# Routing rows to experts: an inverse list, row moves inside the expert stage, and a linear form of a recurrence

## The diff under test

`route`, `experts` and `finish` become one block, `tail`. `mix_and_norm` also stores the normed rows and the residual rows to DRAM (`x_rows`, `h_rows`). Each token's destination is split into a slot and a line. Thirty-two matmuls of one-hot lines against (one-hot slot times token row, one-hot slot times `top_p`) give, for each slot, the token row and the weight of each of its 128 lines. Each slot gathers its rows by that list, and scatters its 128 result rows and its 128 values of `v` to token order. Bias, weighting and `v` are computed on VectorE in the slot, with one of the 32 passes of `count_above` in each of slots 4 to 35. The residual rows and a table `feature_blocks` are read during the slots. The clearing of `sorted_x` goes. The recurrence is written as a three-term linear one (x_{s+2} = drive * x_{s+1} + x_s, with the sign and the factor of i folded into the state), in 26 rounds over spans of 2 outputs, 3 instructions a round, and ratios are taken at the end. Tokens now lie 16 to a partition in the output, and the two features are turned into 192 columns by 12 matmuls of 512 columns against `feature_blocks`. Not shown: the index arithmetic that the old code has too, and the zero rows.

```diff
# mix_and_norm, sync engine: per quad of tiles
+                    sp.wait_ge(dve_done, q * DVE3 + 1 + START)
+                    sp.dma_start(io["h_rows"][here, :].rearrange("(t p) d -> p t d", p=P), H[:, at, :]).then_inc(mem["h_stored"], 16)
+                    sp.wait_ge(xq_kept, q + 1 + START)
+                    sp.dma_start(io["x_rows"][here, 0:D].rearrange("(t p) d -> p t d", p=P), XN2[:, at, :]).then_inc(mem["x_stored"], 16)
+                    sp.dma_start(io["x_rows"][here, D:2 * P].rearrange("(t p) d -> p t d", p=P), XN2[:, at, P:D]).then_inc(mem["x_stored"], 16)
# routing, vector engine, after dest
-                k.chain(dve, dve.tensor_copy(starts[:, :], starts_i[:, :]))
+                dve.tensor_tensor(in_slot[:, :, :], lines[:, 0:SLOTS]..., slot_f[:, :]..., ALU.is_equal).then_inc(slot_ready, 1)
+                dve.tensor_tensor(sends[:, :, 0, :], in_slot[:, :, :], token[:, :]..., ALU.mult).then_inc(slot_ready, 1)
+                for q in range(NQ):
+                    dve.tensor_tensor(in_line[:, at, :], lines[:, :]..., line_f[:, at]..., ALU.is_equal).then_inc(line_ready, 1)
# routing, tensor engine
+                for t in range(NT):
+                    mm = pe.matmul(inverse, in_line[:, t, :], sends[:, t, :, :].rearrange("p a s -> p (a s)"), start=t == 0, stop=t == NT - 1)
# routing, gpsimd
-                for t in range(NT):
-                    pool.indirect_dma_start(io["sorted_x"][:, :], bass.IndirectOffsetOnAxis(dest[:, t:t + 1], 0),
-                                            XN2[:, t, :], None).then_inc(scattered, 16)
-                pool.wait_ge(scattered, 16 * NT)
# experts, gpsimd
-                for s in range(SLOTS):
-                    pool.wait_ge(y_ready, s + 1)
-                    pool.dma_start(io["sorted_y"][s * P:(s + 1) * P, :], ys[:, s % 2, :]).then_inc(y_out[s % 2], 16)
+                for s in range(SLOTS):
+                    pool.wait_ge(y_ready, s + 1)
+                    pool.indirect_dma_start(io["y_rows"][:, :], ...(index[:, s:s + 1], 0), ys[:, s % 2, :], None).then_inc(y_out[s % 2], 16)
+                    if s + DEEP < SLOTS:
+                        gather(s + DEEP)      # waits for t_full of slot s, then xs <- x_rows by source[:, s + DEEP]
+                    pool.wait_ge(v_ready, s + 1)
+                    pool.indirect_dma_start(io["potential"][:, :], ...(index[:, s:s + 1], 0), v[:, s:s + 1], None).then_inc(v_out, 16)
# experts, vector engine
-                    dve.tensor_tensor(ys[:, s % 2, :], ybank(s), w[:, s % DEEP, ATB2:ATB2 + D], ALU.add).then_inc(y_ready, 1)
+                def rows_out(s):
+                    dve.wait_ge(down_done, s + 1)
+                    dve.tensor_tensor(yb[:, s % 2, :], ybank(s), w[:, s % DEEP, ATB2:ATB2 + D], ALU.add).then_inc(biased, 1)
+                    ...
+                    dve.tensor_scalar(ys[:, s % 2, :], yb[:, s % 2, :], tp[:, s:s + 1], None, ALU.mult).then_inc(y_ready, 1)
+                    ... k.on(dve.tensor_tensor_reduce(prod[:, s % 2, :], ys[:, s % 2, :], wv[:, :], 1.0, 0.0, ALU.mult, ALU.add, vraw[:, s:s + 1]))
+                    k.chain(dve, dve.tensor_scalar(vlow[:, s:s + 1], vraw[:, s:s + 1], bv[:, 0:1], -V_MAX, ALU.add, ALU.max))
+                    dve.tensor_scalar(v[:, s:s + 1], vlow[:, s:s + 1], V_MAX, None, ALU.min).then_inc(v_ready, 1)
                 for s in range(SLOTS):
                     if s + 2 < SLOTS:
                         tile(s + 2)
-                    finish(s)
+                    rows_out(s)
+                    if s >= 4 and s - 4 < NT:
+                        count_above(dve, mem, above, ranked, s - 4)
# finish
-                for t in range(NT):     # 32 gathers of 128 rows by dest
-                    pool.indirect_dma_start(Y[:, t, :], None, io["sorted_y"][:, :], ...)
-                count_above(dve, mem, above, ranked, 1)
-                for t in range(NT):
-                    k.on(dve.tensor_scalar(FFN[:, t, :], Y[:, t, :], top_p[:, t:t + 1], None, ALU.mult))
-                    k.on(dve.tensor_tensor_reduce(prod[:, t % 2, :], FFN[:, t, :], wv[:, :], 1.0, 0.0, ALU.mult, ALU.add, v[:, t:t + 1]))
-                for s in range(ROUNDS):     # 32 rounds, 5 instructions in a chain
+                for s in range(ROUNDS):     # 26 rounds
+                    k.on(dve.tensor_tensor(step, now, two[:, :, 1:3, :], ALU.mult))
+                    k.on(dve.tensor_tensor(carry[:, :, :, :], one[:, :, 0:2, :], two[:, :, 0:2, :], ALU.add))
+                    dve.wait_ge(dve_done, k.n)
+                    fresh = k.on(dve.tensor_tensor(state[:, s + 2, :, :, :], step..., carry..., ALU.add))
-                for t in range(NT):
-                    k.chain(dve, dve.scalar_tensor_tensor(out=row[:, t, :], in0=wo2[:, 0, :], scalar=gp[:, 0, t:t + 1], in1=row[:, t, :], ...))
-                    dve.scalar_tensor_tensor(out=row[:, t, :], in0=wo2[:, 1, :], scalar=gp[:, 1, t:t + 1], in1=row[:, t, :], ...)
+                for n in range(4):          # gpsimd: result rows back in token order, plus the residual
+                    pool.tensor_tensor(Y[:, at, :], Y[:, at, :], H2[:, at, :], ALU.add).then_inc(base_ready, 1)
+                for n in range(OUTS):       # 12, tensor engine
+                    pe.matmul(PSB[:, n % 7, :], gT[:, :], blocks[:, 512 * n:512 * n + 512], start=True, stop=True)
+                for n in range(OUTS):       # vector engine
+                    dve.tensor_tensor(flat[:, at], PSB[:, n % 7, :], flat[:, at], ALU.add).then_inc(row_ready, 1)
```

More of the change, by code:

```diff
@@ L37 @@
 SLOTS = NT + E - 1
+PAD = 32
+BROWS = PAD + S + PAD
 START = 1
@@ L175, in _ @@
                         rope_rows(c + 2)
[L176 to L181, removed]
                 sp.wait_ge(stacked, 16 * STACKS * NCH)
@@ L918, in _, with count_above, tail @@
                     assert k.n == DVE3, k.n
[L921 to L935, removed]
+def count_above(dve, mem, above, ranked, n):
+    b, j = divmod(n, TB)
+    if n:
+        dve.wait_ge(ranked, n)
+    dve.tensor_scalar(above[:, :], mem["score_all"][:, b, :], mem["score2"][:, b, j:j + 1], None, ALU.is_gt, ALU.add,
+                      accum_out=mem["rank"][:, n:n + 1]).then_inc(ranked, 1)
+HALF = HC // 2
+WROW = HID + HALF * P + HC + HC * D + D
+AT1B, ATB1, AT2 = HID, HID + HALF * P, HID + HALF * P + HC
+ATB2 = AT2 + HC * D
+DEEP = 4
+LEN, WARM = 2, 24
+SPAN = TB
+WIN = SPAN + 2 * WARM
+ROUNDS = WARM + LEN
+LANES = SPAN // LEN
+BL = B * LANES
+EDGE, SEED = 1e9, 1e-12
+BLOCKS = B * TB
+FEATS = 2 * BLOCKS
+OUTS = NT * D // 512
+H_AT = {6 + 2 * n: n for n in range(8)}
+W_AT = {7 + 4 * n: n for n in range(4)}
+def tail(nc, io, mem, new_sem, out):
+    H, H2, Y, PSB, ident, LG = mem["H"], mem["VALL"], mem["AO"], mem["PSB"], mem["ident"], mem["LG"]
+    top_p, score, rank = mem["top_p"], mem["score"], mem["rank"]
     logits, z = LG[:, 0:NT, 0:E], LG[:, 0:NT, E]
@@ L956, in route @@
         sT = sb("score_rows_sb", [NT, P])
-        above, ranked = sb("above_a", [P, S]), new_sem("ranked_a")
+        in_line = Y[:, :, :].rearrange("p t d -> p (t d)")[:, 0:NT * P].rearrange("p (t n) -> p t n", n=P)
+        in_slot = Y[:, :, :].rearrange("p t d -> p (t d)")[:, NT * P:NT * (P + SLOTS)].rearrange("p (t n) -> p t n", n=SLOTS)
+        sends = sb("sends", [P, NT, 2, SLOTS])
+        pad = sb("pad_rows", [P, SLOTS])
+        source, index = sb("source_rows", [P, SLOTS], i32), sb("slot_rows", [P, SLOTS], i32)
+        tp = sb("slot_top_p", [P, SLOTS])
+        w = sb("expert_w", [P, DEEP, WROW])
+        xs = sb("xs", [P, DEEP, 2 * P])
+        xt = sb("xs_t", [P, 2, 2, P])
+        hid = sb("hidden", [P, 2, HC, P])
+        yb, ys = sb("ys_biased", [P, 2, D]), sb("ys", [P, 2, D])
+        prod = sb("v_products", [P, 2, D])
+        wv, bv, bk = sb("wv_row", [P, D]), sb("v_bias", [P, 1]), sb("bk_scale_sb", [P, 1])
+        vraw, vlow, v = sb("v_raw", [P, SLOTS]), sb("v_low", [P, SLOTS]), sb("v", [P, SLOTS])
+        above = sb("above", [P, S])
+        edge = sb("edge", [B, 2, PAD])
+        win = sb("windows", [P, B, WIN])
+        drive = sends[:, :, :, :].rearrange("p t a s -> p (t a s)")[:, 0:4 * ROUNDS * BL].rearrange("p (a s c n) -> p a s c n", a=2, s=ROUNDS, c=2)
+        state = sb("state", [P, ROUNDS + 2, 2, 4, BL])
+        step, carry = sb("step", [P, 2, 2, BL]), sb("carry", [P, 2, 2, BL])
+        same, cross, size = (sb(n, [P, LEN, 2, 2, BL]) for n in ("same_parts", "cross_parts", "sizes"))
+        real, imag, norm = (sb(n, [P, LEN, 2, BL]) for n in ("ratio_real", "ratio_imag", "ratio_norm"))
+        c = sb("c", [P, B, TB, 2])
+        csq, cn = sb("c_squares", [P, B, TB, 2]), sb("c_norm", [P, B, TB])
+        mask = sb("mask", [P, BLOCKS])
+        g = sb("g", [P, FEATS + 1])
+        gT = sb("gT", [FEATS + 1, P])
         dve_done, pool_done, ex_ready = new_sem("dve4_done"), new_sem("pool4_done"), new_sem("exps_ready")
@@ new lines, in tail @@
```

(223 more changed lines are left out.)

348 lines of the change are left out of this document (89 added, 259 removed).

## The computation

```python
probs = softmax(x @ Wg + bg); top_p = max(probs)
comb = one_hot(argmax(probs, -1), E) * top_p[..., None]
h = gelu(einsum('bnd,edh->ebnh', x, W1) + b1)      # E = 8, H = 768
y = einsum('ebnh,ehd->ebnd', h, W2) + b2
ffn_out = einsum('ebnd,bne->bnd', y, comb)
v = clip(ffn_out @ Wv + bv, -3, 3)
scores = sigmoid(x @ Wm + bm)
mask = scores >= top_k(scores, 204)[-1]            # per sequence
# forward and backward: a_i = d_i - 1/a_{i-1}, d_i = v_i - i (complex)
g = 1 / (a + b - d)
feats = clip(stack([g.re, g.im]) * mask, -10, 10)
out = h_in + ffn_out + bk_scale * (feats @ Wo + bo)
```

## Where the time went without the edit

| quantity | value |
|---|---|
| median of 3 runs | 1348.9 us |
| profiled execution, its own time | 1349.89 us |
| span of its profile | 1348.2 us |
| mean granted clock of TensorE | 0.821 of full |
| TensorE busy | 967.5 us (72%) |
| VectorE busy | 877.1 us (65%) |
| ScalarE busy | 556.5 us (41%) |
| GpSimd busy | 307.6 us (23%) |
| moved by DMA | 116.49 MB |

### One profiled run, no edit

The page is one execution under the profiler, slowest core; times in us unless marked ns, Lnnn a source line. Parts: engine busy times, 40 slices in busy tenths (PEclk is TensorE's granted clock), DMA queues, the critical chain, the costliest instruction groups (busy, mean ns, idle before and its releaser), DMA issues. The chain is left out here.

```text
span 1348.2 us, 19272 instructions
## 1 busy us (share of the span) xinstructions
PE 967.5 (72%) x6955; PEld 511.4 (38%) x6955; DVE 877.1 (65%) x2058; ACT 556.5 (41%) x825; POOL 307.6 (23%) x379
## 2 busy tenths in 40 slices
PE   3987898888888788888978996887009999930000
PEld 2773223222222222222222223776009999930000
DVE  3757868898788788878879841323671111159987
ACT  5121435765555575565557873222003333300000
POOL 5431212233113222312500001000530111135100
PEclk9775869999799899989989987555559999975555
DMA  5442102112101211310310000000339999922003
GB/s 141 117 145 74 45 23 66 44 44 87 37 9 62 71 44 45 87 45 2 111 31 2 2 2 5 0 0 0 121 118 324 324 333 322 332 74 58 14 0 95
DMA packets 64683, 116.49 MB, mean 86 GB/s; under 512 B 19701, under 2 KB 50890, under 8 KB 59218
## 3 DMA queue, kind: packets, MB, share of 16 engines
q1 hardware_dynamic: 58114, 102.05, 22.9%
q0 software_dynamic: 6480, 13.28, 3.7%
HBM read 88.43 MB, written 26.85 MB: 86 GB/s over the span
## 5 line engine op out<-in xcount | busy, mean ns | idle before, releaser
L738 DVE TENSOR_REDUCE piece_max<-PSB 128x1 f32<-128x512 f32 (+2 forms) x960 | 519.6, 603 | 100.1 <-PE PSB L656 56.5
L711 ACT ACTIVATE probs<-PSB 128x1024 f32<-128x1024 f32 x480 | 414.2, 896 | 277.0 <-PE PSB L676 274.5
L656 PE MATMUL PSB<-KT,QT 48*128 48x512 f16 (+2 forms) x960 | 300.5, 375 | 70.4 <-DVE piece_max L738 50.9
L676 PE MATMUL PSB<-QT,KT 50*128 50x512 f16 x960 | 281.5, 368 | 20.6 <-DMA QT<-shifts 13.4
L692 PE MATMUL PSB<-probs,VG 128*32 128x512 f32 (+3 forms) x1920 | 238.3, 570 | 0.3 <-POOL probs L633 0.3
L656 PEld LDWEIGHTS PSB<-KT,QT 48*128 48x128 f16 x960 | 76.9, 95 | 333.7 <-DVE piece_max L738 273.2
L633 POOL TENSOR_SCALAR_AFFINE_SELECT probs<-probs 128x512 f32<-128x512 f32 x96 | 60.9, 635 | 376.0 <-ACT probs L711 376.0
L1163 ACT ACTIVATE hidden<-PSB,expert_w 128x128 f32<-128x128 f32 x234 | 64.8, 375 | 121.5 <-PE PSB L1134 121.5
L676 PEld LDWEIGHTS PSB<-QT,KT 50*128 50x128 f16 x960 | 76.8, 95 | 67.1 <-ACT probs L711 43.3
L659 PE MATMUL PSB<-masks,mask_rows 64*128 64x128 bf16 x384 | 82.9, 231 | 0.0
L1143 PE MATMUL PSB<-expert_w,hidden 128*128 128x192 f32 x468 | 82.6, 326 | 0.0
(11 more groups left out here) (233 smaller groups left out, 1265.5 us busy)
## 6 DMA issues: line engine op xcount, KB each, us to landing
expert_w<-in_experts SPq DMA_DIRECT2D x39, 1251.0 KB, 7.9
rope<-in_rope SPq DMA_DIRECT2D x24, 512.0 KB, 3.8
parts<-rotated_split SPq DMA_DIRECT2D x48, 256.0 KB, 2.3
QT<-parts SPq DMA_DIRECT2D x144, 32.0 KB, 1.8
KT<-parts SPq DMA_DIRECT2D x144, 32.0 KB, 1.8
xs<-sorted_x SPq DMA_DIRECT2D x39, 96.0 KB, 5.4
sorted_y<-ys POOLq DMA_DIRECT2D x39, 96.0 KB, 6.2
out_h<-out_rows SPq DMA_DIRECT2D x8, 384.0 KB, 2.6
```

The lines of the kernel that those rows point to most:

```text
L656: mm = pe.matmul(bank[:, 0:w], QT[at, r % 2, pr, q0:q0 + P], KT[at, r % 2, pr, k0:k0 + w], start=True, stop=kc != c)
L676: mm = pe.matmul(sbank(pr)[:, par, q0:CH], KT[at, r % 2, pr, j * P:(j + 1) * P], QT[at, r % 2, pr, c * CH + q0:(c + 1) * CH], start=True, ...
L711: act.activation(probs[:, step % NBUF, 2 * pr:2 * pr + 2, q0:CH], sbank(pr)[:, :, q0:CH], ACT.Exp, scale=1.0 / HD ** 0.5).then_inc(p_full, 1)
L738: dve.tensor_reduce(tops[:, h * CT + qt, kc:kc + 1], ring(item)[:, 0:piece_width(c, qt, kc)], AX.X, ALU.max).then_inc(ring_free, 1)
```

## On the chip

The edit cost 1.5% of the run time.

The changed kernel takes 1365.19 us, the median of 4 runs (1364.33 to 1369.63), against 1347.66 us of 4 runs before (1339.91 to 1352.39). The ratio is 1.0146, with a 95% interval of 1.0107 to 1.0185: it is slower by 1.5%, clear of noise but less than 2% (the two medians alone give 1.3%). The profiled execution took 1365.25 us, its span is 1363.0 us, its mean granted clock 0.833.

What follows compares the result with a forecast made beforehand. It took scatters to bound the front, TensorE's work the slots and serial VectorE work behind the gathers the end: 1348.9 - 33 + 15 - 100 = about 1231 us, range 1207 to 1262.

Steps and rivals of the forecast that it cites:

- The front: From destinations to first expert matmul, 59 us before: the scatters leave the path, 26 us expected, so 33 us less.
- The 32 matmuls: One-hot matmuls of 78 columns between destinations and first expert matmul: about 14 us at the half clock.
- The added stores of rows beside the mixing stage: Stores during the mixing stage: should cost nothing, as the queue is idle there.
- The slots: The 39 expert slots, 4.66 us each before: about 5.05 us a slot, so 15 us more in all.
- The step of the prediction that failed: In the slots: late gather, 4-byte scatters and 4.7 MB more reads together add about 0.4 us a slot.
- The other part of the same step: In the slots: gather s+4, issued only after y of slot s, comes near or past its transpose two slots later.
- VectorE fill nearly the whole period: In each slot: a 2.35 us count pass and about 2 us of other work nearly fill VectorE's 4.66 us period.
- The end: From the last slot's output to the span's end, 157 us before: 57 us expected, so 100 us less.
- Landing the last scatters and loading the windows: After the last slot, before the recurrence: scatter and window load take 8 us.
- The recurrence: In the end stretch: falls from 160 chained instructions to 26 rounds of about 0.6 us, 16 us.
- the twelve 512-column matmuls: In the end stretch, turning the features into columns: 22 us at the half clock.
- The rival named: In the slots: late gather and many small packets make each wait a full landing round, 8.1 us, 1354 us total; slower 0.02.

## Review

### Why the prediction was wrong

The prediction said 1231 us, a gain of 8.7%; the kernel takes 1365.19 us and is 1.5% slower.

**The main cause.** Each of the 39 slots scatters 128 values of v, 4 bytes each, to a dense array in DRAM, where neighbouring tokens lie 4 bytes apart. These scatters make the DMA engines stall, and the loads of the weights with them: a 10,008-byte packet of weights took 722 ns in the mean instead of 450, gathered rows landed 10.5 us after their issue (5.8 with the scatters of v moved away), and the slots took 311.9 us instead of 181.4. The 4992 weight packets alone are 272 ns longer each; spread evenly over the 16 DMA engines, that is an estimated 85 us on each, about what the scatters cost. With nothing changed but 64 bytes between the values, the slots took 225.1 us and the kernel 1283.17 us; with the scatters moved behind the slots, 223.1 us. The scatters 64 bytes apart are the same in number and size, so neither the count of small packets nor their size alone is the cause, but small writes that lie near each other. A third scatter of 768 bytes a token in place of v's, to the same list of tokens, cost 3 us. Whether two writes within one slot collide or those of successive slots was not tried, nor which part of memory holds them up.

The Trainium skill, DMA: Bandwidth & Descriptors, section Specifications, gives 512 bytes as the least transfer for line rate and says that the engines do a read-modify-write below it. That rule does not tell the two layouts apart: 4-byte writes 64 bytes apart left the slots as fast as no v at all (225.1 against 223.1 us), and the measurement decides. Such a read-modify-write could be what makes close writes wait for each other; no run here shows it.

**The front, 33 us less forecast.** It was 29.4: from the destinations to the first expert matmul 29.5 us instead of 58.9. Right. The 32 matmuls took 13.9 us where 14 were forecast, at the half clock (granted 0.50). The added stores of rows beside the mixing stage were forecast to cost nothing, and no cost shows: the destinations came at 942.0 us, against 950.8 before.

**The slots, forecast at 5.05 us each.** They took 8.0 us. The step of the prediction that failed is the one that put the late gather, the 4-byte scatters and 4.7 MB of added reads together at about 0.4 us a slot. It priced the scatters of v by their number and bytes; they cost 87 us, or 2.2 us a slot, by stalls. The other part of the same step was right in kind: a gather issued only after the slot's rows comes too late. With v out of the slots, issuing it one step earlier was worth 30 us, 0.8 us a slot; a slot then takes 4.95 us. That leaves 12 us over the kernel before, about the 15 forecast for everything; what makes up these 12 us was not tried. The prediction had VectorE fill nearly the whole period of 4.66 us. It is not the limit in the changed kernel: 56 of 120 us in the slots, some 4.0 us of each.

**The end, 100 us less forecast.** It was 77.6; two terms were too small. Landing the last scatters and loading the windows was put at 8 us and took 16.4 (1283.4 to 1299.8), of which 8.9 are the wait for v, again the dense scatters. The recurrence was put at 16 us for 26 rounds and took about 31. In 24 of its 26 rounds an instruction takes 0.22 or 0.29 us and a round 0.72 us where 0.6 was forecast, which makes 3 us in all. The rest went in the third and fourth rounds, beside which GpSimd adds the residual rows to the results (timeline):

```profile
1302.42 6.79 POOL L1159 TENSOR_TENSOR AO<-AO,VALL 128x1536 f32<-128x1536 f32 x2 [13.71 <-DMA AO<-y_rows]
1302.43 3.48 DVE L1367 TENSOR_TENSOR step<-sends,state 128x64 f32<-128x64 f32 x1
1305.83 3.45 DVE L1369 TENSOR_TENSOR carry<-state 128x64 f32<-128x64 f32 x1
```

An instruction of 64 columns takes 3.48 us instead of 0.22: it ends when GpSimd's ends. Four such adds of 3.4 us stood beside four instructions of VectorE, which cost some 13 us. The prediction had no term for them. The Trainium skill, SBUF — State Buffer, section SBUF: two separate sides, says that GpSimd and a VectorE instruction with two SBUF inputs hold one pair of ports exclusively, for a whole instruction. The trace agrees with that rule: each wait is as long as a whole GpSimd instruction (3.4 us). The sixteen passes, the gathers by token and the long adds did leave the path, and the twelve 512-column matmuls took 20.8 us where 22 were forecast.

**The rival named.** The strongest way to a slower time in the prediction was that a late gather and many small packets make every slot wait for a full round of landings, 8.1 us a slot and 1354 us; a slower time had a chance of 0.02. The kernel took 8.0 us a slot and 1365 us. That the numbers are so near is in part luck, as the mechanism was half right: the gather is late, but 87 of the 130 us lost in the slots came from where the small writes fall, not from how many there are, and without that its landing takes 5.8 us and not 10.5. The rival also gave back 130 us for front and end, which the prediction's own terms put at 133. The trace of the kernel before held no scatter of single values at all, so it could bound the issue of one and not its landing; the chance should have said so.

### What to carry to other kernels

Price a scatter by where its writes fall, not only by bytes and count: 4-byte values scattered into a dense array slowed the loads and gathers beside them, and here the cure was a stride of 64 bytes. When the DMA engines are busy and move less than before, compare the duration of packets that were not changed; if their mean rises with the same median, look for the small writes beside them. Issue a gather as soon as its buffer is free, and keep GpSimd's long elementwise work out of a chain of short VectorE instructions.

### What the runs showed of the hardware

- The same 39 scatters of 128 4-byte values leave the slots at 311.9 us when neighbours lie 4 bytes apart, 225.1 us at 64 bytes and 229.2 us at 512; without them in the slots it is 223.1 us.
- The stall is not confined to the queue that scatters. Of the weight packets, which another queue carries, 15.7% took over 1 us instead of 4.1%, up to 7.8 us where before the longest took 2.3, while the median stayed at 376 ns.
- A VectorE instruction of 0.22 us took 3.4 to 3.5 us beside a GpSimd add of 3.4 us.
